# Expert rows written in place of added by DMA, both sums at the end, and the last stage's work on three engines

### What is the reference?

```python
h = layernorm(x) * (1 + ca) + sa
x = x + ga * causal_attention(h)          # 16 heads of 8, low-rank q and k
h = layernorm(x) * (1 + cb) + sb
# feed-forward: a shared expert plus the best 2 of 8 routed experts
scores = sigmoid(h @ gate_w + bias); top_scores, top_idx = top_k(scores, 2)
w = top_scores / (sum(top_scores) + 1e-6)          # per token, 2 experts
combined = sum_r w[r] * (gelu(h @ up[e_r] + up_b) @ down[e_r] + down_b) * 0.1
shared = (gelu(h @ sw_up + sb_up) @ sw_down + sb_down) * 0.1
out = shared + combined
out = out / (max(abs(out), axis=-1) + 1e-6)
x = x + gb * out
```

### Which lines change?

The expert tiles' sends write rows in place of adding to them. So the second half needs no zeros, the first half needs no shared sums, and the shared sums stay in `acc`. In the final stage GpSimd adds the rows of rank 0 to `acc`, VectorE those of rank 1; GpSimd multiplies by the gate as before; of the four 128x128 pieces of a chunk VectorE multiplies by the reciprocal and adds x in three, and for the fourth ScalarE multiplies and GpSimd adds x.

```diff
-ZERO_ROWS = 8
-ZERO_AT = [(0, u, 0) for u in (2, 5, 8, 10)]
...
-        second = qk[:, 4096:4096 + NT * D].rearrange("p (n d) -> p n d", n=NT)
+        routed = qk[:, 4096:4096 + 2 * NT * D].rearrange("p (r n d) -> p r n d", r=2, n=NT)
...
@@ SyncE
-                    if last and s[0] == "exp" and s[1:] in ZERO_AT:
-                        zero_second(ZERO_AT.index(s[1:]))
...
-                sp.dma_start(acc[:, 4 * c:4 * c + 4, :], res[:, 0, 4 * c:4 * c + 4, :]).then_inc(results_loaded[c], 16)
-                sp.dma_start(second[:, 4 * c:4 * c + 4, :], res[:, 1, 4 * c:4 * c + 4, :]).then_inc(results_loaded[c], 16)
+                for r in range(2):
+                    sp.dma_start(routed[:, r, 4 * c:4 * c + 4, :], res[:, r, 4 * c:4 * c + 4, :])\
+                      .then_inc(results_loaded[c], 16)
             for m in range(NC):
                 sp.wait_ge(fin_done, m + 1)
+                sp.wait_ge(last_done, m + 1)
...
@@ GpSimd
-                    pool.wait_ge(prefilled, 16 * (PREFILLS + len(ZERO_AT)))
+                    pool.wait_ge(prefilled, 16 * PREFILLS)
...
-                        slot_out[:, k, t, :], None, bounds_check=2 * B * T - 1, oob_is_err=False, compute_op=ALU.add)\
+                        slot_out[:, k, t, :], None, bounds_check=2 * B * T - 1, oob_is_err=False)\
                         .then_inc(results_sent[k], 16)
 
-            pool.wait_ge(acc_stored, 16 * NC)
             slot_tiles(pool, send)
...
-            for m in range(NC):
-                pool.wait_ge(summed, m + 1)
-                pool.tensor_tensor(fin[:, m, :, :], acc[:, 4 * m:4 * m + 4, :],
-                                   gate_tenth[:, m // 2:m // 2 + 1, :].broadcast_to([P, 4, D]), ALU.mult)\
-                    .then_inc(gated, 1)
+            for m in range(NC + 2):
+                if m < NC:
+                    pool.wait_ge(results_loaded[m], 32)
+                    a = acc[:, 4 * m:4 * m + 4, :]
+                    pool.tensor_tensor(a, a, routed[:, 0, 4 * m:4 * m + 4, :], ALU.add).then_inc(rank0_added, 1)
+                if 1 <= m <= NC:
+                    n = m - 1
+                    pool.wait_ge(summed, n + 1)
+                    pool.tensor_tensor(fin[:, n, :, :], acc[:, 4 * n:4 * n + 4, :],
+                                       gate_tenth[:, n // 2:n // 2 + 1, :].broadcast_to([P, 4, D]), ALU.mult)\
+                        .then_inc(gated, 1)
+                if m >= 2:
+                    n = m - 2
+                    pool.wait_ge(scaled, n + 1)
+                    pool.tensor_tensor(fin[:, n, 3, :], fin[:, n, 3, :], x_sb[:, 4 * n + 3, :], ALU.add)\
+                        .then_inc(last_done, 1)
...
@@ ScalarE
-                act.wait_ge(shared_copied, c + 1)
-                act.dma_start(res[:, 0, 4 * c:4 * c + 4, :], acc[:, 4 * c:4 * c + 4, :]).then_inc(acc_stored, 16)
...
+            for m in range(NC):
+                act.wait_ge(inverted, m + 1)
+                act.wait_ge(gated, m + 1)
+                act.activation(fin[:, m, 3, :], fin[:, m, 3, :], ACT.Copy, scale=amax_inv[:, m % 2, 3:4])\
+                    .then_inc(scaled, 1)
...
@@ VectorE, the final stage
-                    dve.wait_ge(results_loaded[m], 32)
+                    dve.wait_ge(rank0_added, m + 1)
                     sums = acc[:, 4 * m:4 * m + 4, :]
-                    dve.tensor_tensor(sums, sums, second[:, 4 * m:4 * m + 4, :], ALU.add).then_inc(summed, 1)
+                    dve.tensor_tensor(sums, sums, routed[:, 1, 4 * m:4 * m + 4, :], ALU.add).then_inc(summed, 1)
...
-                    for t in range(4):
+                    for t in range(3):
...
                 if m < NC:
                     dve.wait_ge(fin_step, 2 * m + 2)
+                    if m >= 2:
+                        dve.wait_ge(scaled, m - 1)
                     dve.reciprocal(amax_inv[:, m % 2, :], amax[:, m % 2, :]).then_inc(inverted, 1)
```

More of the change, by code:

```diff
@@ L544, in adaln_block @@
         wt_copied = sem("wt_copied")
-        acc_stored = sem("acc_stored")
         prefilled = sem("prefilled")
@@ L576, in adaln_block @@
         summed = sem("summed")
+        rank0_added = sem("rank0_added")
+        scaled = sem("scaled")
+        last_done = sem("last_done")
         gated = sem("gated")
@@ L669, in prefill @@
                   .then_inc(prefilled, 16)
[L671 to L675, removed]
             def store_shift(b, q, t):
@@ L1046, in _ @@
             batches(act, body)
-            res = result_dram.rearrange("(r n p) d -> p r n d", r=2, p=P)
             def gelus_of(c):
```

### Where does the old version spend its time?

One profiled execution on the slowest core, in us unless ns is written; L12 is line 12 of the kernel. 1 busy time (PEld: TensorE's weight loads), 2 busy tenths in 40 slices (PEclk: granted clock), 3 DMA queues, 4 the chain that ended last, 5 costly groups with the idle time before them and its releaser, 6 DMA issues. The chain is left out here.

```text
span 920.6 us, 18088 instructions
## 1 busy us (share of the span) xinstructions
PE 789.9 (86%) x5562; PEld 472.3 (51%) x5562; DVE 566.7 (62%) x1271; ACT 469.5 (51%) x962; POOL 408.4 (44%) x495
## 2 busy tenths in 40 slices
PE   3739999999899997999999999998899399999920
PEld 3413454444344443454454444453677399999920
DVE  3269877777877785776786786646442034444438
ACT  0200666655766663666756655745554155555500
POOL 2200243221352444234343553223777468888853
PEclk9955899999999999799998999989999799999965
DMA  5161412443222543122343400042222335455436
GB/s 105 35 171 53 136 56 88 136 127 94 64 75 68 155 124 89 39 71 69 117 133 87 120 26 2 2 115 82 69 86 77 87 45 76 63 70 68 61 94 180
DMA packets 104532, 78.65 MB, mean 85 GB/s; under 512 B 11849, under 2 KB 99666, under 8 KB 102018
## 3 DMA queue, kind: packets, MB, share of 16 engines
q1 hardware_dynamic: 84546, 65.92, 25.6%
q0 software_dynamic: 13280, 8.48, 6.6%
q10 hardware_dynamic: 6624, 3.21, 1.5%
HBM read 36.88 MB, written 41.12 MB: 85 GB/s over the span
## 5 line engine op out<-in xcount | busy, mean ns | idle before, releaser
L1489 DVE TENSOR_REDUCE rowmax<-bank 128x1 f32<-128x512 f32 (+3 forms) x608 | 362.7, 654 | 124.4 <-PE bank L1170 80.7
L1029 ACT ACTIVATE probs<-bank 128x512 f32<-128x512 f32 (+1 forms) x608 | 301.3, 593 | 147.4 <-PE bank L1257 146.0
L1167 PE MATMUL bank<-QK 72*128 72x512 bf16 (+3 forms) x768 | 230.0, 351 | 19.0 <-DMA QK<-qk_parts 18.4
L1257 PE MATMUL bank<-QK 75*128 75x512 bf16 (+3 forms) x768 | 211.5, 340 | 14.9 <-ACT probs L1029 9.9
L1273 PE MATMUL bank<-probs,vg 128*32 128x512 f32 (+3 forms) x1536 | 155.4, 522 | 2.0 <-POOL probs L889 2.0
L889 POOL TENSOR_SCALAR_AFFINE_SELECT probs<-probs 128x512 f32<-128x512 f32 x128 | 82.2, 652 | 166.9 <-ACT probs L1029 156.8
L1167 PEld LDWEIGHTS bank<-QK 72*128 72x128 bf16 x768 | 74.0, 101 | 126.7 <-DVE rowmax L1489 55.6
L952 POOL DMA_INDIRECT routed_results<-QK x78 | 121.6, 1559 | 38.8 <-issue 38.8
L1257 PEld LDWEIGHTS bank<-QK 75*128 75x128 bf16 x768 | 72.4, 101 | 93.6 <-ACT probs L1029 57.3
L1170 PE MATMUL bank<-maskb,identb 128*128 128x128 bf16 x512 | 104.5, 232 | 0.0
L852 POOL TENSOR_SCALAR gparts<-gmax 128x32 bf16<-128x32 f32 x16 | 4.7, 295 | 188.8 <-DVE gmax L1496 188.8
(11 more groups left out here) (188 smaller groups left out, 765.9 us busy)
## 6 DMA issues: line engine op xcount, KB each, us to landing
routed_rows<-empty_row SPq DMA_DIRECT2D x48, 390.0 KB, 4.3
QK<-qk_parts SPq DMA_DIRECT2D x96, 192.0 KB
qk_parts<-parts SPq DMA_DIRECT2D x16, 384.0 KB, 2.6
QK<-routed_rows SPq DMA_DIRECT2D x39, 130.0 KB, 2.3
routed_results<-empty_row SPq DMA_DIRECT2D x4, 512.0 KB, 6.4
v_all<-in_down_w SPq DMA_DIRECT2D x8, 256.0 KB, 5.2
probs<-in_up_w SPq DMA_DIRECT2D x1, 2048.0 KB, 8.1
routed_results<-y_all ACTq DMA_DIRECT2D x8, 256.0 KB, 2.4
```

What stands on the lines that cost most here:

```text
L1029: act.activation(pr4[:, u % PR, h:h + pack(w), 0:w], exp_bank[XBANK[nx][0]][:, 0:w * pack(w)].rearrange("p (h t) -> p h t", h=pack(w)), AC ...
L1167: m = mm(bank[:, w * n:w * n + w], QS4[0:KA, q % NG, h0 + n, P * i:P * i + P], KS4[0:KA, q % NG, h0 + n, c0:c0 + w], start=True, stop=not ...
L1257: m = mm(exp_bank[bank][:, w * n:w * n + w], KS4[0:KB, q, h + n, P * j:P * j + P], QS4[0:KB, q, h + n, t0:t0 + w], start=True, stop=True)
L1489: dve.tensor_reduce(rowmax[:, q % 2, h0:h0 + nh, i, c0 // CH], row_bank[RBANK[NR * (q % NG) + f][0]][:, 0:w * nh].rearrange("p (h s) -> p ...
```

### How long did it take before?

| what | us |
|---|---|
| median of 3 runs (lowest, highest) | 925.47 (915.24, 932.43) |
| the profiled execution: its time, its span | 922.42, 920.6 |
| busy in the span: PE, DVE, ACT, POOL | 789.9, 566.7, 469.5, 408.4 |
| stretch 820 to 860: busy PE, DVE, ACT, POOL of 40.00 | 40.00, 17.93, 22.69, 33.38 |
| stretch 900 to 920.6: busy PE, DVE, ACT, POOL of 20.60 | 0.00, 17.42, 0.00, 6.34 |
| first GpSimd send of an expert tile starts at | 741.83 |
| first load of the final stage issued at | 888.97 |
| first and last VectorE operation of the final stage start at | 892.68, 916.64 |
| in one chunk of it on VectorE: add, maximum, four multiply-adds | 0.65, 0.69, 1.13 |

### What happened to the run time?

The edit cost 1.1% of the run time.

The changed kernel took 931.3 us, the median of 4 runs (929.2 to 937.17), against 924.17 us for 4 runs of the kernel before; the ratio is 1.0106, with a 95% interval from 1.0055 to 1.0157. It is slower by about 1%. The profiled execution has a span of 934.9 us, against 920.6. Of these 14.3 us, 5.6 lie ahead of the first send of an expert tile, which starts at 747.40 us in place of 741.83. From there to the end of VectorE's last weighting of a tile it is 138.8 us in both kernels; that moment is 886.15 us in place of 880.59.

What follows compares the result with a forecast made beforehand. The final stage was taken as bound by VectorE and GpSimd taking turns, 4.4 us a chunk. 925.5 - 3.5 (sends) + 9 (chunks) + 1.3 (first addition) gave about 932 us; predicted 931 us, between 921 and 940.

Steps and rivals of the forecast that it cites:

- Plain sends end the backlog: End of the expert tiles: sends without addition cost GpSimd near 0.98 us, so the last send ends 3.5 us sooner.
- VectorE and GpSimd exclude each other: Final stage: VectorE's two-SBUF-operand operations don't run beside GpSimd's; 4.4 us a chunk, 1.3 us more, 9 us over seven chunks.
- GpSimd's addition ahead of the first chunk: Start of the final stage: the new GpSimd addition before the first chunk costs 1.3 us.
- Nothing after the last chunk: End of the program: the forecast's sum has no term for time after the final stage's last chunk.
- The sum: Whole kernel: 925.5 - 3.5 + 9 + 1.3 = about 932 us.
- The way to near 945 us: Final stage: all four two-operand VectorE steps each wait out a whole GpSimd operation, a chunk near 6 us.

### Why was the prediction right, and where its sum was not?

The kernel became 1.06% slower (interval 0.55 to 1.57%): 931.3 us, with about 932 as the forecast's sum. **The main cause is that VectorE's multiply-adds, which read two operands from SBUF, stand still while GpSimd makes the additions that the change gave it.** Three of them take 2.15 us a chunk where four took 1.13 before, and a chunk of the final stage takes 4.10 us where it took 3.07. From VectorE's first addition to its last, eight chunks, that comes to 6.70 us, out of 8.74 that the changed kernel is longer from the last weighted expert tile on. With the same three reading their added operand from PSUM they take 0.85 us and a chunk 3.30. In the kernel before, an idle GpSimd addition that nothing waits for stretched the four to 1.99 us and a chunk to 3.94, and a GpSimd fill, which only writes, left them at 1.13 and 3.07 in the one run taken. So it is neither a dependence between the engines nor GpSimd's being busy. The Trainium skill states it so in "SBUF — State Buffer", section "Who interferes with whom": a VectorE instruction with two SBUF inputs contends with a GpSimd instruction that reads SBUF, and not with one that only writes it. The traces agree, with 1.99 us beside the addition and 1.13 beside the fill.

Two additions of GpSimd fall on the multiply-adds in the changed kernel. In the last chunk but one, where only the small one is left (adding x to the fourth piece, 0.45 us), the three take 1.14 us, 0.29 over their 0.85, and the chunk takes 3.09 us. So the fourth piece, moved off VectorE to save 0.28 us, costs as much in waiting as it saves, and the whole 1.03 us a chunk are the price of the 128x512 addition.

Point by point:

- *Plain sends end the backlog, in which GpSimd's sends lag behind the last tile, worth 3.5 us.* Right at that place. A send costs GpSimd 0.98 us in place of 1.56, and the last one ends 3.90 us after the last tile is weighted, in place of 7.09: 3.19 us gained. The plain send keeps its bounds check and costs no more than the dispatch's, which has none (0.98 us), so the check was not what cost the time. The expert tiles took as long as before, 138.8 us. What the plain sends cost at the end of the program was not foreseen; it stands below under the drain.
- *VectorE and GpSimd exclude each other, so a chunk takes 2.9 + 1.5 = 4.4 us.* The mechanism was right, the size not. The sum took every two-operand operation of VectorE to lie beside GpSimd. In the four steady chunks VectorE's addition does not (0.66 us, as before): GpSimd has nothing to do then but wait for its result. Of the two-operand steps only the multiply-adds wait, 2.15 - 0.85 = 1.30 us, and the fourth one that they lost gives back 0.28: about 1.03 us a chunk in place of 1.3. The chunks are not alike either. The second took 5.83 us, 2.75 more than before, and there VectorE's addition did lie beside GpSimd's (1.61 us); the last but one took 3.09. From the first addition to the last it is 6.70 us, where 9 were forecast.
- *GpSimd's addition ahead of the first chunk costs 1.3 us.* Right: 1.29.
- *Nothing after the last chunk.* Wrong, by omission. GpSimd ends its part with a drain that ends 6.5 us after its last operation. Before, GpSimd's last operation ended 2.5 us ahead of VectorE's, and the drain, then 4.4 us long by the same count, was over when the last store had landed. Now GpSimd has the last piece, and the program waits 3.6 us for the drain with nothing else to do. With that one piece given back to VectorE the wait fell to 1.8 us, and with the plain sends and the final stage divided as before it was 1.6. So by these runs about half of the wait is the last piece's, and the rest comes with the plain sends, behind which the drain is 2.0 us longer: they pay back there about half of the 3.19 us that they gain. Why the drain is longer stays open.
- *The sum.* 9 + 1.3 - 3.5 = 6.8 us was forecast, and the traces show 8.7 us from the last weighted tile on. A chunk's cost set too high (2.3 us) and a drain left out (3.85 us at the end of the span) partly made up for each other, so the closeness of the total is in part luck. The steps that failed are these two; the way the time moved, and the exclusion behind it, were forecast.
- *The way to near 945 us*, in which each two-operand step waits out a whole GpSimd operation, was not what happened: in a steady chunk only two of the four steps waited, 1.30 us together, and the chunk took 4.10 us.

With the plain sends kept, and GpSimd's and ScalarE's new work in the final stage given back to VectorE, it was 44.0 us from the last weighted tile to the end, between the 40.0 of before and the 48.75 of the change. VectorE's second addition costs 0.7 us a chunk there (3.80 us), less than the 1.03 that GpSimd's costs by making VectorE wait.

### What carries over to other kernels?

Before work is moved from VectorE to GpSimd, look at what VectorE does at the same moment. If both read SBUF and VectorE's operation has two operands there, the moved time comes back as a wait, on top of GpSimd's slower operation (1.26 us for an addition that VectorE makes in 0.66). Here the multiply-adds kept their pace beside GpSimd's additions with one operand in PSUM, and with both in SBUF beside a fill that only writes. A small share moved can cost as much in waiting as it saves, as the fourth piece did. And give the last work of a program to an engine that closes quickly: look at when each engine's drain ends against the landing of the last store.

### What was not expected of the hardware?

- GpSimd's drain at the end of the program ends 4.4 to 4.5 us after its last operation in the three kernels whose sends add (before, idle addition, idle fill), and 6.4 to 6.5 us after it in the five traces with plain sends. What it waits for was not tried.
- An indirect DMA that adds costs GpSimd 0.58 us more to issue than one that writes (1.56 and 0.98 us).
- A 128x4 tensor_scalar of VectorE, with one operand, ends with GpSimd's operation in the steady chunks, in the kernel before too: 914.80 + 0.61 = 915.41 us against 914.12 + 1.26 = 915.38 us for the multiplication by the gate, and the multiply-adds start there (915.33 us). So before the change GpSimd's multiplication and VectorE's multiply-adds already followed each other in a chunk. Whether it is held up or only recorded longer was not tried.
- Beside the GpSimd fill the record of that operation ends with the fill (906.96 + 1.50 = 908.46 against 907.49 + 0.95 = 908.44 us), and so do those of the first three multiply-adds, the longest 0.98 us in place of 0.34. But the four still took 1.13 us together, so the ends in the record moved and the pace did not.
